# Softplus in one ScalarE instruction, and five inflow products per tile on GpSimd

**Profile.** The page is one execution under the profiler, slowest core; times in us unless marked ns, Lnnn a source line. Parts: engine busy times, 40 slices in busy tenths (PEclk is TensorE's granted clock), DMA queues, the critical chain, the costliest instruction groups (busy, mean ns, idle before and its releaser), DMA issues. The chain is left out here.

```text
span 2424.0 us, 32876 instructions; the slowest of 8 cores (2392.2 to 2424.0 us)
## 1 busy us (share of the span) xinstructions
PE 2002.8 (83%) x10662; PEld 1406.6 (58%) x10662; DVE 2106.6 (87%) x2379; ACT 1692.5 (70%) x3129; POOL 1584.6 (65%) x874
## 2 busy tenths in 40 slices
PE   1757888888789888988898889888888897869997
PEld 0345565655556565656565656566556665648786
DVE  4469998999999999999999999999999999942344
ACT  1468877877787788777777787777777777623353
POOL 1047777766766687767676777677767878724474
PEclk9878999999999999999999999999999999989999
DMA  9050006100610051004300231014000501050000
GB/s 261 21 148 1 1 2 157 48 14 1 158 35 27 1 146 47 27 1 90 102 28 1 60 116 44 1 28 148 31 14 2 157 31 48 1 186 27 1 1 35
DMA packets 92844, 136.39 MB, mean 56 GB/s; under 512 B 26656, under 2 KB 51360, under 8 KB 91648
## 3 DMA queue, kind: packets, MB, share of 16 engines
q1 hardware_dynamic: 88976, 126.95, 18.4%
q10 hardware_dynamic: 3696, 7.34, 0.9%
HBM read 121.86 MB, written 12.40 MB: 55 GB/s over the span
## 5 line engine op out<-in xcount | busy, mean ns | idle before, releaser
L852 POOL TENSOR_TENSOR hs<-hs,c_rows 128x1024 f32<-128x1024 f32 x512 | 1116.5, 2184 | 541.1 <-DVE hs L808 534.3
L808 DVE TENSOR_TENSOR_SCAN hs<-bank,carry,hs 128x512 f32<-128x512 f32 x576 | 711.5, 1265 | 13.7 <-ACT bank L556 13.7
L1039 PEld LDWEIGHTS bank<-identity,hs 128*128 128x128 f32 x4096 | 483.1, 142 | 212.9 <-issue 198.1
L808 DVE TENSOR_TENSOR_SCAN hs<-da,carry,bank 128x512 f32<-128x512 f32 x448 | 567.8, 1267 | 24.9 <-PE bank L895 18.7
L556 ACT ACTIVATE bank<-delta,neg_a 128x512 f32<-128x512 f32 x576 | 393.5, 686 | 230.5 <-DVE hs L808 206.9
L1039 PE MATMUL bank<-identity,hs 128*128 128x128 f32 x4096 | 547.5, 274 | 0.0
L895 PE MATMUL bank<-b_diag,du_t 128*128 128x128 f32 x2560 | 368.1, 289 | 106.3 <-DVE hs L808 91.6
L895 PEld LDWEIGHTS bank<-b_diag,du_t 128*128 128x128 f32 x2560 | 325.0, 199 | 136.6 <-issue 67.8
L795 DVE TENSOR_TENSOR hs<-bank,b_rows 128x512 f32<-128x512 f32 x576 | 384.5, 668 | 8.4 <-DMA b_rows<-b_and_c_rows 7.6
L556 ACT ACTIVATE da<-delta,neg_a 128x512 f32<-128x512 f32 x448 | 319.6, 714 | 78.0 <-DVE hs L808 77.6
L929 PE MATMUL bank<-xn,w_in 128*128 128x512 f32 x512 | 272.8, 626 | 38.5 <-DVE xs L743 27.5
(11 more groups left out here) (188 smaller groups left out, 2819.2 us busy)
## 6 DMA issues: line engine op xcount, KB each, us to landing
c_rows<-b_and_c_rows SPq DMA_DIRECT2D x64, 512.0 KB, 9.6
b_rows<-b_and_c_rows SPq DMA_DIRECT2D x72, 256.0 KB, 9.9
w_out<-in_out_proj SPq DMA_DIRECT2D x30, 512.0 KB, 3.8
b_diag<-b_diagonals SPq DMA_DIRECT2D x40, 256.0 KB, 7.1
c_rows<-in_x SPq DMA_DIRECT2D x4, 2048.0 KB, 10.5
x<-x SPq DMA_DIRECT2D x8, 1024.0 KB, 16.7
xn<-in_x ACTq DMA_DIRECT2D x7, 1024.0 KB, 15.9
xres<-in_x SPq DMA_DIRECT2D x28, 256.0 KB, 5.5
```

Of the source, the lines that this page charges most:

```text
L808: dve.tensor_tensor_scan(state(step), decay, inflow, carry[:, STATE * j + n:STATE * j + n + 1], ALU.mult, ALU.add).then_inc(h_ready, 1)
L852: pool.tensor_tensor(hs[:, two, 0:T], hs[:, two, 1:], c_rows[:, n - 1:n + 1, :], ALU.mult).then_inc(hc_ready, 2)
L1039: mm = pe.matmul(y_ps[:, q * P:(q + 1) * P], weighted(STATE * (JT * c + js) + ns)[:, q * P:(q + 1) * P], identity[:, :], start=ns == 0 and ...
```

**Starting point.**

| | before |
|---|---|
| runs | 2425.67, 2444.64, 2508.34 us; median 2444.64 |
| profiled execution, span of the slowest core | 2424.0 us (the fastest core 2392.2) |
| VectorE (DVE) busy | 2106.6 us, 87% |
| TensorE (PE) busy | 2002.8 us, 83% |
| ScalarE (ACT) busy | 1692.5 us, 70% |
| GpSimd (POOL) busy | 1584.6 us, 65% |

**Computes.**

```python
delta = jax.nn.softplus(dt @ dt_proj_w.T + dt_proj_b)
A = -jnp.exp(A_log)                     # 1024 channels x 16 states
def step(h, inp):
    u_t, d_t, b_t, c_t = inp
    dA = jnp.exp(d_t[..., None] * A)                       # decay
    dBu = (d_t * u_t)[..., None] * b_t[:, None, :]         # inflow
    h = dA * h + dBu
    y = jnp.einsum('bdn,bn->bd', h, c_t)
    return (h, y)
```

**Change tried.** Softplus becomes one ScalarE instruction that writes delta. The step on VectorE, the two on GpSimd and three buffers (`sp_e`, `sp_w`, `sp_l`) go; a buffer `y_turned` takes the other use of `sp_l`. du is made at slot 3 of a tile and not at slot 9, and has two buffers. The inflows of the states 3, 5, 8, 11 and 15 are made by GpSimd from `du` in SBUF, each three or four slots ahead of its scan; VectorE keeps those of 2, 7, 12 and 14.

```diff
-BY_VECTOR = (2, 3, 5, 7, 8, 11, 12, 14, 15)
+BY_VECTOR = (2, 7, 12, 14)
+BY_POOL = (3, 5, 8, 11, 15)
+POOL_INFLOW = {15: 3, 1: 5, 5: 8, 7: 11, 11: 15}
-DT_MM, SP_ABS, SP_EXP, SP_LN, SP_REST, SP_SUM, SP_DELTA = 14, 1, 1, 5, 5, 7, 9
-DU, DU_TURN, DU_T, DU_COPY = 9, DU_AFTER - 1, DU_AFTER, 14
+DT_MM, SOFTPLUS = 14, 1
+DU, DU_TURN, DU_T, DU_COPY = 3, DU_AFTER - 1, DU_AFTER, 14
...
 # scalar_chunk
-                                if n == SP_ABS:
+                                if n == SOFTPLUS:
                                     act.wait_ge(dt_mm, nt + 1)
-                                    wait(act, delta_ready, nt)
-                                    wait(act, sp_sum, nt)
-                                    act.activation(sp_e[:, :], pb[:, :], ACT.Abs,
-                                                   bias=b_dt[:, jn:jn + 1]).then_inc(sp_exp, 1)
                                     wait(act, da_ready, STATE * tile)
                                     wait(act, du_ready, tile)
-                                    act.activation(delta[:, jn % 2, :], pb[:, :], ACT.Relu,
-                                                   bias=b_dt[:, jn:jn + 1]).then_inc(dt_read, 1)
-                                if n == SP_EXP:
-                                    act.wait_ge(sp_exp, 2 * nt + 1)
-                                    act.activation(sp_e[:, :], sp_e[:, :], ACT.Exp, scale=-1.0).then_inc(sp_exp, 1)
-                                if n == SP_EXP + 1:
-                                    act.wait_ge(sp_exp, 2 * nt + 2)
-                                    act.activation(sp_w[:, :], sp_e[:, :], ACT.Identity,
-                                                   bias=one).then_inc(sp_step, 1)
-                                if n == SP_LN:
-                                    act.wait_ge(sp_rest, nt + 1)
-                                    act.activation(sp_e[:, :], sp_e[:, :], ACT.Ln, bias=one).then_inc(sp_ln, 1)
+                                    act.activation(delta[:, jn % 2, :], pb[:, :], ACT.Softplus,
+                                                   bias=b_dt[:, jn:jn + 1]).then_inc(delta_ready, 1)
...
 # vector_chunk
-                            if (front if j == JT - 1 else scan) and n == SP_REST:
-                                dve.wait_ge(sp_step, tile + 2)
-                                dve.scalar_tensor_tensor(sp_w[:, :], sp_w[:, :], -1.0, sp_e[:, :], ALU.add,
-                                                         ALU.subtract).then_inc(sp_rest, 1)
...
-                                dve.tensor_tensor(state(step + 1), du_ps[:, :], b_rows[:, v, :],
+                                dve.tensor_tensor(state(step + 1), du_ps[:, :], b_rows[:, row, :],
                                                   ALU.mult).then_inc(dbu_ready, 1)
...
-                                if n in BY_VECTOR:
-                                    dve.wait_ge(dbu_ready, N_V * tile + BY_VECTOR.index(n) + 1)
+                                if n in BROADCAST:
+                                    if n in BY_VECTOR:
+                                        dve.wait_ge(dbu_ready, N_V * tile + BY_VECTOR.index(n) + 1)
+                                    else:
+                                        dve.wait_ge(dbu_pool, N_P * tile + BY_POOL.index(n) + 1)
...
 # gpsimd_chunk
-                            if (front if j == JT - 1 else scan) and n == SP_SUM:
...
-                            if (front if j == JT - 1 else scan) and n == SP_DELTA:
...
-                                wait(pool, du_turned, nt)
-                                wait(pool, du_copied, nt)
+                                wait(pool, du_turned, nt - 1)
+                                wait(pool, du_copied, nt - 1)
                                 settle(pool, pool_fence)
-                                pool.tensor_tensor(du[:, :], delta[:, jn % 2, :], xs[:, cn % 2, jn, :],
+                                pool.tensor_tensor(du[:, nt % 2, :], delta[:, jn % 2, :], xs[:, cn % 2, jn, :],
                                                    ALU.mult).then_inc(du_ready, 1)
+
+                            if n in POOL_INFLOW:
+                                m = POOL_INFLOW[n]
+                                at = step - n + (m if m > n else STATE + m)
+                                to, cb = at // STATE, at // STEPS
+                                if scan if m > n or j < JT - 1 else front:
+                                    number = N_P * to + BY_POOL.index(m)
+                                    row = BROADCAST.index(m)
+                                    pool.wait_ge(du_ready, to + 1)
+                                    if to % JT == 0:
+                                        pool.wait_ge(b_loaded[row], 16 * (cb + 1))
+                                    wait(pool, n_summed, at + 1 - H_RING)
+                                    wait(pool, carried, (at - H_RING) // CARRIES + 1)
+                                    pool.tensor_tensor(state(at), du[:, to % 2, :], b_rows[:, row, :],
+                                                       ALU.mult).then_inc(dbu_pool, 1)
```

More of the change, by code:

```diff
@@ L33 @@
 BY_DIAG = tuple(n for n in BY_TENSOR if n not in BY_SCALAR)
-N_V, N_T, N_S, N_G = len(BY_VECTOR), len(BY_TENSOR), len(BY_SCALAR), len(BY_DIAG)
+BROADCAST = tuple(sorted(BY_VECTOR + BY_POOL))
+N_V, N_T, N_S, N_G, N_P = len(BY_VECTOR), len(BY_TENSOR), len(BY_SCALAR), len(BY_DIAG), len(BY_POOL)
+N_B = len(BROADCAST)
+POOL_INFLOW = {15: 3, 1: 5, 5: 8, 7: 11, 11: 15}
 SCALE_LEAD, SCALED_RING = 3, 2
@@ L199, in mamba_and_linear_attention @@
             c_rows = sb("c_rows", [P, STATE, T], layer0)
-            b_rows = sb("b_rows", [P, N_V, T], layer0)
+            b_rows = sb("b_rows", [P, N_B, T], layer0)
             b_diag = sb("b_diag", [P, N_G, BLOCKS, P], layer0)
@@ L211, in mamba_and_linear_attention @@
             carry = sb("carry", [P, STEPS], layer0)
-            sp_e = sb("sp_e", [P, T], layer0)
-            sp_w = sb("sp_w", [P, T], layer0)
-            sp_l = sb("sp_l", [P, T], layer0)
+            y_turned = sb("y_turned", [P, T], layer0)
             delta = sb("delta", [P, 2, T], layer0)
-            du = sb("du", [P, T], layer0)
+            du = sb("du", [P, 2, T], layer0)
             du_t = sb("du_t", [P, 2, T], layer0)
@@ L395, in mamba_and_linear_attention @@
             c_loaded = [sem(f"c_loaded{n}") for n in range(0, STATE, 2)]
-            b_loaded = [sem(f"b_loaded{v}") for v in range(N_V)]
+            b_loaded = [sem(f"b_loaded{v}") for v in range(N_B)]
             dt_mm = sem("dt_mm")
[L398 to L403, removed]
             delta_ready = sem("delta_ready")
@@ L415, in mamba_and_linear_attention @@
             dbu_ready = sem("dbu_ready")
+            dbu_pool = sem("dbu_pool")
             h_ready = sem("h_ready")
@@ L514, in sync_chunk @@
                         for n in range(STATE):
-                            if n in BY_VECTOR:
-                                v = BY_VECTOR.index(n)
-                                wait(sp, dbu_ready, N_V * (JT * (c + 1) - 1) + v + 1)
+                            if n in BROADCAST:
+                                v = BROADCAST.index(n)
+                                if n in BY_VECTOR:
+                                    wait(sp, dbu_ready, N_V * (JT * (c + 1) - 1) + BY_VECTOR.index(n) + 1)
+                                else:
+                                    wait(sp, dbu_pool, N_P * (JT * (c + 1) - 1) + BY_POOL.index(n) + 1)
                                 sp.dma_start(b_rows[:, v, :],
@@ L686, in scalar_chunk @@
                                     wait(act, dbu_ready, N_V * nt)
-                                    act.activation(du_ps[:, :], du[:, :], ACT.Copy).then_inc(du_copied, 1)
+                                    act.activation(du_ps[:, :], du[:, nt % 2, :], ACT.Copy).then_inc(du_copied, 1)
                             if n == Y_COPY and ((scan and j > 0) or (project and j == 0)):
@@ L691, in scalar_chunk @@
                                 wait(act, y_back, tile - 1)
-                                act.activation(sp_l[:, :], y_ps[:, :], ACT.Copy).then_inc(y_copied, 1)
+                                act.activation(y_turned[:, :], y_ps[:, :], ACT.Copy).then_inc(y_copied, 1)
                             if scan and n == Z_TANH:
@@ L790, in vector_chunk @@
                                     dve.wait_ge(du_copied, tile + 1)
+                                row = BROADCAST.index(nn)
                                 if j == 0:
-                                    dve.wait_ge(b_loaded[v], 16 * (c + 1))
+                                    dve.wait_ge(b_loaded[row], 16 * (c + 1))
                                 wait(dve, n_summed, step + 2 - H_RING)
                                 wait(dve, carried, carries_done(1 - H_RING))
-                                dve.tensor_tensor(state(step + 1), du_ps[:, :], b_rows[:, v, :],
```

(8 more changed lines are left out.)

**Forecast.** VectorE was taken to bound the scan stage: a 31.2 us tile less about 3.9 us, plus 1.1 us of new waits, makes 28.3 us. Saving 2.9 us x 64 = 186 us from 2444.64 gives about 2260 us, range 2195 to 2350.

**After the run.** Faster: a run takes 6.3% less time than it did.

The changed kernel takes 2272.24 us, the median of 4 runs (2255.18 to 2301.54). Against the kernel before on the same chip (four runs, 2425.67 to 2521.86) the ratio is 0.937, with a 95% interval of 0.9287 to 0.9453: faster by about 6%. The profiled execution went from a span of 2424.0 to one of 2253.4 us, 170.6 us less.

The account below looks back on a forecast made before the run.

Parts of the forecast that it names:

- VectorE is on the path: Scan stage: VectorE sets the pace, busy 294.74 of 300 us, so all of about 3.9 us removed per tile counts.
- one sum: GpSimd per tile: 22.7 us of work, less two adds of 1.27 us, plus five products of the same shape, about 26.5 us.
- Size of VectorE's relief: VectorE per tile: five inflow products of 0.58 us and one softplus step of 1.09 us go, about 3.9 us together.
- the 27.2 us that were said to be left: Tile of the scan stage: about 27.2 us remain of 31.2 after VectorE's loss of about 3.9 us.
- New waits: Scan stage: 1.1 us of new waits per tile, an estimate, bringing the tile to 28.3 us.
- The length of a tile before: Scan stage: 31.2 us per tile, from 154 GpSimd paired products in 600 us, eight to a tile, 64 tiles in all.
- Who takes over: Scan stage after the change: light tiles go by GpSimd (26.5 us) or TensorE (26.7 us), heavy ones by VectorE.
- The table loads: ScalarE: two loads of 1.28 us per tile remain, moved to a tile's second state, where VectorE has fewer products to cover them.
- The way to end slower: Scan stage: five GpSimd products each 1.27 us late, 6.4 us against 3.9 saved, about 2605 us; slower had chance 0.07.

**Why the prediction was right, and where it missed.**

The main cause: VectorE set the pace of the scan stage (busy 294.74 of 300 us in the middle of it), and the change takes 242 us of work from it (2105.2 to 1863.0 us busy, median of the cores). Of these, 167 us reached the stage (1979.4 to 1812.2 us), and 75 us became waits, mostly in the tiles in which GpSimd or TensorE now has hardly any idle time. The forecast time, 2260 us, lies 12 us from the measured median of 2272.24 us, and its range held it. That it came so near is in part luck: the gain was forecast 19 us too large, and it was taken from a median of 2444.64 us, which lies 19 us above the fastest run of the kernel before.

- **VectorE is on the path.** It was predicted that what leaves VectorE counts in full. With softplus in one instruction and all products still on VectorE, its busy time fell by 64 us and the stage by 62.4 us: that held.
- **The two halves need each other.** The prediction put GpSimd's two lost adds and five new products into one sum, and 26.5 us came out, just under VectorE. With the five products but the old softplus GpSimd kept the two adds, was busy 280.81 of 300 us, and the ratio was 0.9803, although VectorE's busy time had fallen by 150.6 us. With only three of the products moved it was 0.9729. The new softplus thus gives more than its own 62 us: it frees GpSimd for the products, and it removes the VectorE step that waits for GpSimd. The two halves alone save 62.4 and 47.7 us of the stage, together 167.2.
- **Size of VectorE's relief.** Predicted 3.9 us per tile, measured 242 / 64 = 3.8. (The terms of the sum, 2.9 and 1.09, make 3.99, and the 27.2 us that were said to be left use 4.0.) The softplus step was taken as 1.09 us of VectorE's own work. Alone it takes 0.68 us; the rest is time in which it waits for GpSimd.
- **New waits.** Estimated at 1.1 us per tile, with no sum behind it; measured 75 / 64 = 1.2.
- **The length of a tile before: mis-sized.** It was read as 31.2 us from one stretch of 600 us in the middle, and 2.9 us were taken off all 64 tiles. In the first seven chunks a tile took 31.4 us before and 28.6 us after; in the last, which prepares no next chunk, 27.8 and 26.1 us. Over the whole stage that is 30.9 and 28.3 us, so the gain is 167 us in the stage, not 186, and the ratio 0.937 where 2260 / 2444.64 is 0.925. That the 28.3 us agrees with the forecast comes from the short last chunk.
- **Who takes over.** It was predicted that the tiles with little extra work for VectorE go by GpSimd or TensorE, and the heavy ones by VectorE. The stage as a whole seems to deny it: sparing GpSimd 2.5 us per tile shortened it by 9.0 us in all, and leaving out half of TensorE's gate projection by 9 us on the core compared. Tile by tile it held in the main. In a middle chunk VectorE is busy 26.21 us in the third tile and TensorE all of its 30.04; with half of the gate projection left out this tile took 28.33. In the first tile GpSimd is busy 27.70 of 28.00 us, and with two of its products left out this tile took 26.5 (the sixth tile, at a lower granted clock more often, took that back). In the last chunk, light for VectorE, GpSimd sets the pace of the first and the fifth to seventh tile (busy 25.31 of 25.31 us in one of them, which took 23.21 with the two products left out). The fifth to seventh tile of a middle chunk go by VectorE (30.10 of 30.31, 28.80 of 29.31 and 26.08 of 26.30 us), the seventh although it is a light one. In the second, heavy for VectorE, and the fourth, 1.7 and 1.1 us of waits are left, and their cause stays open.
- **The table loads.** The prediction warned that they come where VectorE has less to cover them. With Relu in place of Softplus, which needs no switch, the stage was 1810.1 against 1812.2 us, although 156 us of ScalarE's work was gone: they cost next to nothing in the end. The waits moved to GpSimd in part, and the 0.7 us that the second tile of a chunk gained were lost again in the sixth, which ran more often at a granted clock of 0.94. In the trace an exponential ends at 1121.83 us, the table is loaded from 1121.85 for 1.28 us, and Softplus starts at 1123.15. The Trainium skill, "ScalarE: Activation LUTs", section "What ACT_TABLE_LOAD costs", gives a load of about 1283 ns and a drain of about 1380 ns, 2.66 us for a switch; the load agrees, the switch here took 1.32 us from instruction to instruction, and the measurement decides.
- **The way to end slower** was that GpSimd delivers each product a whole product late. VectorE waited 9.0 us for them in 1200 us: that did not happen. Each is made three or four states ahead, which would explain it; no run with a shorter lead was made.

**What to carry to other kernels.**

When work moves from a full engine to one with room, count the receiver's whole load and what else leaves it: the same five products gave 2% while GpSimd still had its two adds, and with these gone the whole change gave 6%. When VectorE, TensorE and GpSimd are each about 90% busy over a stage, look at each repeated unit by itself before saying which engine sets the pace: here VectorE, TensorE and GpSimd hold different tiles. Then leave work out to see, for an engine without idle time need not be the one that holds the unit. Sparing one of them shortens its own tiles (1.7 us for 1.7 us left out in TensorE's tile) and leaves most others as they were, so the stage as a whole shows little; and a lower granted clock elsewhere can take the gain back, so compare units at the same clock. A named wait in the profile isn't yet a price: without the table switches the wait for ScalarE's decays shrank, and a longer wait for GpSimd took its place. Read the length of a repeated unit over the whole stage, not from one stretch of it.

**What the runs showed of the hardware that was not expected.**

- Softplus takes 687 ns, and Relu in its place, with the same operands, 669 ns: the function made a difference of 18 ns. The Trainium skill, "ScalarE activation tables: per-element evaluation and per-set limits", section "What a function is on this engine", says that with the same operands the instruction costs the same whichever table is read; the trace agrees to within these 18 ns.
- A product of 128x512 takes GpSimd 1282 ns and VectorE 676 ns, 1.9 times as long. VectorE's took 668 ns before, so GpSimd's 50 us more of work in 300 (218.33 to 268.26) slowed it by about 1%, and the scans not at all (1265 ns before, 1263 after; where the decay comes from SBUF, 1267 and 1270). Each of these VectorE instructions reads one of its inputs of 512 columns from PSUM. I had put nothing into the sum for such a slowdown, and for these nothing was due.
- VectorE's softplus step, with both inputs in SBUF, did wait for GpSimd. In the kernel before it took 0.68 us where no GpSimd instruction was under way, or one just about to end (16 of 64 steps), and 1.19 us on average in the others, which ended about 0.55 us after the GpSimd instruction's end. With five products on GpSimd and the old softplus it took 1.6 us on average and up to 6.4 us. The whole change has no such instruction left in its scan loop.
